# Softmax sums as three bfloat16 parts, and the second batch normed over six heads by way of DRAM

## The edit

Sums: `psums` has one buffer instead of two. Its top 16 bits are read in place as a bfloat16 part (every second 16-bit place); VectorE subtracts this part, GpSimd takes the same part off the rest, and TensorE sums the three parts in bfloat16, four query tiles at a time. The sum of the first half of the queries comes at the end of its own head, that of the second half in the next head, after the first product with v. The first block of `psums` is copied with a causal select instead of a product with ones.

Norm: the eight tiles of the second batch are normed and turned in heads 6, 9, 10, 10, 11, 12, 13 and 13. Each goes through a single buffer (`xnorm`) and a pair of buffers (`turned`) to DRAM. After the projections in head 14 four loads of 1 MB bring it back into `xt_lo` and `xt_hi`. The statistics move from heads 2 to 9 into heads 1 to 4, two tiles to a head.

```diff
-LN_HEAD, LN_STATS, LN_ROOT = 14, 2, 11
+LN_PLACES = [(6, 1), (9, 1), (10, 1), (10, 5), (11, 1), (12, 1), (13, 1), (13, 5)]
+LN_STATS, LN_ROOT = 1, 4
...
-    EXTRA.setdefault((LN_STATS + t, 8), []).insert(0, ("st1", t))
+    EXTRA.setdefault((LN_STATS + t // 2, 8), []).insert(0, ("st1", t))
+    head, gap = LN_PLACES[t]
+    EXTRA[(head, gap)], EXTRA[(head, gap + 2)] = [("xn", t)], [("ln", t)]
...
-    return (x[0] + s[0] + early[0] + c[0] + x[1] + s[1] + early[1] + c[1] + v + x[2] + s[2] + total + o[0] + late[0]
-            + k[0] + x[3] + c[2] + o[1] + x[4] + s[3] + late[1] + o[2] + x[5] + k[1] + c[3] + o[3] + x[6] + s[4] + o[4]
-            + o[5] + x[7] + c[4] + o[6] + o[7] + x[8])
+    return (x[0] + s[0] + early[0] + c[0] + x[1] + s[1] + early[1] + c[1] + v + x[2] + s[2] + o[0] + late[0]
+            + k[0] + x[3] + c[2] + total[1] + o[1] + x[4] + s[3] + late[1] + o[2] + x[5] + k[1] + c[3] + o[3] + x[6] + s[4] + o[4]
+            + o[5] + x[7] + c[4] + o[6] + o[7] + total[0] + x[8])
...
# SyncE, in the loop over heads
+                for t in [t for t in range(NT) if LN_PLACES[t][0] == h]:
+                    sp.wait_ge(bank_read, EMPTIED[JOB[LN_JOB[t]]])
+                    for i in range(2):
+                        sp.dma_start(turned_d[i][:, :, t * P:(t + 1) * P], turned[i][:, :, :].bitcast(F32)
+                                     ).then_inc(turned_stored, 16)
+                if h == H - 2:
+                    sp.wait_ge(bank_filled, JOB[(h, "q", 1)] + 1)
+                    sp.wait_ge(turned_stored, 16 * 2 * NT)
+                    for half in range(2):
+                        pos = slice(half * 512, half * 512 + 512)
+                        for i, dst in enumerate((xt_lo, xt_hi)):
+                            sp.dma_start(dst[:, :, pos].bitcast(F32), turned_d[i][:, :, pos]).then_inc(turned_in[half], 16)
...
# TensorE
-            def sum_probs(i, h):
-                pe.wait_ge(p_added, (h + 1) * ADDS)
+            def sum_probs(i, h, half):
+                pe.wait_ge(psums_left_2, 2 * h + half + 1)
                 dst = bank(i)
-                for t in range(NT):
-                    last = mm(dst[:, t:t + 1], psums[:, h % 2, t * P:(t + 1) * P], ones[:, :], start=True, stop=True)
+                for t in range(4):
+                    q = slice(t * P, (t + 1) * P)
+                    all_q = slice((4 * half + t) * P, (4 * half + t + 1) * P)
+                    mm(dst[:, t:t + 1], leading(psums[:, all_q]), ones_b[:, :], start=True, stop=False)
+                    mm(dst[:, t:t + 1], leading(psums_1[:, q]), ones_b[:, :], start=False, stop=False)
+                    last = mm(dst[:, t:t + 1], psums_2[:, q], ones_b[:, :], start=False, stop=True)
...
-                            pe.wait_ge(bank_read, EMPTIED[JOB[LN_JOB[4 * n + 3]]])
+                            pe.wait_ge(turned_in[n], 32)
...
# ScalarE
-                        if n > 1:
-                            act.wait_ge(bank_filled, JOB[LN_JOB[n - 2]] + 1)
+                        if n:
+                            act.wait_ge(turned_stored, 16 * 2 * n)
...
# VectorE: half 0 ahead of the bias of unit 3, half 1 after the bias of unit 1 of the next head
+            def split_sums(h, half):
+                dve.wait_ge(p_added, h * ADDS + (11 if half else 4))
+                if h or half:
+                    dve.wait_ge(bank_filled, (sum_job(h, 0) if half else sum_job(h - 1, 1)) + 1)
+                own = psums[:, half * 512:half * 512 + 512]
+                v.tensor_tensor(psums_1[:, :], own, leading(own), ALU.subtract).then_inc(psums_left_1, 1)
...
# GpSimd: half 0 at the end of unit 2, half 1 at the end of unit 0 of the next head
+                if u in (0, 2) and h:
+                    pool.wait_ge(bank_filled, sum_job(h - 1, u // 2) + 1)
...
-                    p.tensor_tensor(psums[:, h % 2, 0:P], pr(0, 0, P), ones[:, :].to_broadcast([P, P]), ALU.mult
-                                    ).then_inc(p_added, 1)
+                    p.affine_select(out=psums[:, 0:P], in_=pr(0, 0, P), compare_op=ALU.is_ge, fill=0.0, base=0,
+                                    pattern=[[1, P]], channel_multiplier=-1).then_inc(p_added, 1)
...
+            def split_sums(h, half):
+                pool.wait_ge(psums_left_1, 2 * h + half + 1)
+                p.tensor_tensor(psums_2[:, :], psums_1[:, :], leading(psums_1[:, :]), ALU.subtract
+                                ).then_inc(psums_left_2, 1)
```

More of the change, by code:

```diff
@@ L66, in w_of @@
     return WEIGHTS.index((batch, kind, i))
-LN_HEAD, LN_STATS, LN_ROOT = 14, 2, 11
+LN_PLACES = [(6, 1), (9, 1), (10, 1), (10, 5), (11, 1), (12, 1), (13, 1), (13, 5)]
+LN_STATS, LN_ROOT = 1, 4
 L2_STATS, L2_ROOT, L2_NORM, L2_HEAD = 18, 26, 27, 28
 EXTRA = {
-    (LN_HEAD, 1): [("xn", 0), ("xn", 1)], (LN_HEAD, 2): [("ln", 0)], (LN_HEAD, 3): [("xn", 2), ("ln", 1)],
-    (LN_HEAD, 4): [("xn", 3), ("ln", 2)], (LN_HEAD, 5): [("xn", 4), ("ln", 3)], (LN_HEAD, 6): [("xn", 5), ("ln", 4)],
-    (LN_HEAD, 7): [("xn", 6), ("ln", 5)], (LN_HEAD + 1, 0): [("xn", 7), ("ln", 6)], (LN_HEAD + 1, 1): [("ln", 7)],
     (LN_ROOT, 8): [("var1", 0)], (LN_ROOT + 1, 4): [("root1", 0)], (LN_ROOT + 1, 8): [("norm1", 0)],
@@ L95, in steps @@
     if h == HEADS:
-        return ([("pv", u - LAG) for u in range(LAG)] + [("sum", 0)] + [("out", t) for t in range(NT)])
+        return ([("pv", u - LAG) for u in range(LAG)] + [("sum", 1)] + [("out", t) for t in range(NT)])
     more = h < HEADS - 1
@@ L101, in steps @@
     o = [[("out", t)] if h else [] for t in range(NT)]
-    total = [("sum", 0)] if h else []
+    total = [[("sum", 0)], [("sum", 1)] if h else []]
     s = [[("qk", u)] for u in range(NU)]
@@ L107, in steps @@
         early, late = [[], []], q
-    elif h == LN_HEAD + 1:
-        early, late = [q[0], []], [[], q[1]]
     else:
         early, late = q, [[], []]
-    return (x[0] + s[0] + early[0] + c[0] + x[1] + s[1] + early[1] + c[1] + v + x[2] + s[2] + total + o[0] + late[0]
-            + k[0] + x[3] + c[2] + o[1] + x[4] + s[3] + late[1] + o[2] + x[5] + k[1] + c[3] + o[3] + x[6] + s[4] + o[4]
-            + o[5] + x[7] + c[4] + o[6] + o[7] + x[8])
+    return (x[0] + s[0] + early[0] + c[0] + x[1] + s[1] + early[1] + c[1] + v + x[2] + s[2] + o[0] + late[0]
+            + k[0] + x[3] + c[2] + total[1] + o[1] + x[4] + s[3] + late[1] + o[2] + x[5] + k[1] + c[3] + o[3] + x[6] + s[4] + o[4]
+            + o[5] + x[7] + c[4] + o[6] + o[7] + total[0] + x[8])
 PRELUDE = ([(-1, "q", 0), (-1, "k", 0), (-1, "q", 1), (-1, "k", 1)] + [(-1, "v", j) for j in range(NT // 2)])
@@ L142, in rope_hooks @@
         for n in range(2):
-            found[4 if h == LN_HEAD + 1 and n else 3 + n if late else 1 + n].append((h, "q", n))
+            found[3 + n if late else 1 + n].append((h, "q", n))
             if h % REP == REP - 1:
@@ L158, in w_hooks, with sum_job @@
     if h < HEADS - 1 and (h + 1) % (2 * REP) == 0:
-        found[3 if h == LN_HEAD + 1 else 2] = w_of("v", (h + 1) // REP)
+        found[2] = w_of("v", (h + 1) // REP)
         found[4] = w_of("v", (h + 1) // REP + 1)
     return found
+def sum_job(h, half):
+    return JOB[(h + half, "sum", half)]
 def w_done(k):
@@ L184, in block_kernel @@
 def block_kernel(nc, x, w, wo, bo, cosines, sines, negslopes, reach_near, reach_far, ident_in, token_in, spare_in,
-                 slot_ids_in, expert_ids_in, earlier_in, router, weight, scale, masks, rows_d, out):
+                 slot_ids_in, expert_ids_in, earlier_in, router, weight, scale, masks, rows_d, turned_d, out):
     ctx = ExitStack()
@@ L210, in block_kernel @@
         ones = sb("ones", [P, 1])
+        ones_b = sb("ones_b", [P, 1], BF16)
         minus_half = sb("minus_half", [P, 1])
@@ L220, in block_kernel @@
         r0 = place[0]
-        xnorm = sb("xnorm", [P, 2, D])
+        xnorm = at(place[0], "xnorm", [P, D])
+        turned = [sb("turned_lo", [P, DC, P], F32R), sb("turned_hi", [P, DC, P], F32R)]
         bo_t = sb("bo_t", [P, D])
@@ L271, in block_kernel @@
         p_lo = sb("p_lo", [P, S_SLOTS, 1024], F32R)
-        psums = sb("psums", [P, 2, T])
+        psums = sb("psums", [P, T])
+        psums_1 = sb("psums_1", [P, 512])
+        psums_2 = sb("psums_2", [P, 512], BF16)
         probs_end = place[0]
@@ L280, in block_kernel @@
         far = sb("far", [P, 7 * P])
-        p0 = probs_end - 8192
+        p0 = probs_end - 7168
         w_first = at(p0, "w_first", [P, DC * DH])
@@ L323, in block_kernel, with leading @@
         work = ctx.enter_context(nc.psum_tensor("work", [P, 2, 512], F32))
+        def leading(ap):
+            return ap.bitcast(BF16).rearrange("p (n a) -> p n a", a=2)[:, :, 1]
         weight_ps = score_ps[:, :, :].rearrange("p a n -> p (a n)")
@@ L340, in block_kernel @@
         ln_turned, ln_hi, ln_lo = sem("ln_turned"), sem("ln_hi"), sem("ln_lo")
+        turned_stored, turned_in = sem("turned_stored"), [sem(f"turned_in{i}") for i in range(2)]
```

(61 more changed lines are left out.)

## What the kernel has to compute

```python
q = rope((ln(x) @ Wq)...)          # 16 heads of 128
k, v = rope((ln(x) @ Wk)...), ...  # 4 groups, each shared by 4 heads
scores = (q @ k.T + alibi) / sqrt(128)
scores = 30 * tanh(scores / 30)
probs = softmax(where(causal, scores, -inf))
x = x + (probs @ v) @ Wo + bo
...
x = x + expert_of(top1(softmax(ln(x) @ router.T)))(ln(x)) * top1_weight
```

## Baseline

| what | before |
|---|---|
| median time | 1195.78 us |
| profiled execution: its time, its span | 1195.59 us, 1193.8 us |
| granted TensorE clock, mean | 0.981 |
| TensorE busy | 1116.9 us (94%) |
| VectorE busy | 938.6 us (79%) |
| GpSimd busy | 832.1 us (70%) |
| ScalarE busy | 646.9 us (54%) |

### One profiled run, no edit

The page is one execution under the profiler, slowest core; times in us unless marked ns, Lnnn a source line. Parts: engine busy times, 40 slices in busy tenths (PEclk is TensorE's granted clock), DMA queues, the critical chain, the costliest instruction groups (busy, mean ns, idle before and its releaser), DMA issues. The chain is left out here.

```text
span 1193.8 us, 15854 instructions
## 1 busy us (share of the span) xinstructions
PE 1116.9 (94%) x5551; PEld 890.3 (75%) x5551; DVE 938.6 (79%) x1250; ACT 646.9 (54%) x833; POOL 832.1 (70%) x839
## 2 busy tenths in 40 slices
PE   4989999999999998889999999999999988779996
PEld 4878888888888887788888888888887777344443
DVE  7778888885888997758888888688887777877773
ACT  3476566664666666545666666556676655311110
POOL 3697888785878885587888888667976555135552
PEclk9999999999999998999999999999999999889998
DMA  5020000001000000000200000100000207758871
GB/s 194 19 90 26 27 18 19 18 27 37 18 18 27 19 19 18 18 27 19 96 28 18 26 19 27 27 19 18 27 19 18 80 9 296 316 205 307 305 275 38
DMA packets 31150, 84.63 MB, mean 71 GB/s; under 512 B 6871, under 2 KB 7383, under 8 KB 26848
## 3 DMA queue, kind: packets, MB, share of 16 engines
q1 hardware_dynamic: 22416, 66.23, 16.5%
q0 software_dynamic: 7168, 12.60, 3.1%
q10 hardware_dynamic: 1488, 4.78, 1.0%
HBM read 79.40 MB, written 16.78 MB: 81 GB/s over the span
## 5 line engine op out<-in xcount | busy, mean ns | idle before, releaser
L1355 POOL TENSOR_TENSOR psums<-psums,probs 128x512 f32<-128x512 f32 (+3 forms) x256 | 265.7, 1038 | 74.7 <-ACT probs L761 60.3
L758 ACT ACTIVATE probs<-probs 128x1024 f32<-128x1024 f32 (+1 forms) x160 | 155.9, 975 | 177.8 <-DVE probs L990 177.3
L996 DVE TENSOR_TENSOR p_lo<-probs,p_hi 128x1024 fp32r<-128x1024 f32 (+1 forms) x160 | 194.9, 1218 | 19.7 <-ACT p_hi L771 19.0
L1037 DVE SCALAR_TENSOR_TENSOR acc<-work,rinv,acc 128x512 f32<-128x512 f32 x248 | 179.6, 744 | 31.7 <-PE work L489 31.1
L771 ACT ACTIVATE p_hi<-probs 128x1024 fp32r<-128x1024 f32 (+1 forms) x160 | 155.0, 969 | 68.3 <-POOL probs L1345 48.0
L761 ACT ACTIVATE probs<-probs 128x1024 f32<-128x1024 f32 (+1 forms) x160 | 156.2, 976 | 5.2
L487 PE MATMUL ctx_ps<-p_hi,v_hi 128*128 128x512 f32 (+3 forms) x384 | 131.4, 342 | 7.6 <-DVE p_lo L996 7.3
L487 PE MATMUL work<-xt_hi,w_hi 128*128 128x512 f32 x320 | 129.7, 405 | 6.3 <-DVE xt_lo L1018 4.2
L487 PE MATMUL score_ps<-q_hi,k_hi 128*128 128x512 f32 (+3 forms) x384 | 133.4, 348 | 0.3 <-POOL k_lo L1333 0.3
L488 PE MATMUL score_ps<-q_lo,k_hi 128*128 128x512 f32 (+3 forms) x384 | 133.3, 347 | 0.0
L489 PE MATMUL score_ps<-q_hi,k_lo 128*128 128x512 f32 (+3 forms) x384 | 133.2, 347 | 0.0
(11 more groups left out here) (148 smaller groups left out, 2383.6 us busy)
## 6 DMA issues: line engine op xcount, KB each, us to landing
mask<-masks_dram SPq DMA_DIRECT2D x32, 1024.0 KB, 8.5
w_in<-w_dram SPq DMA_DIRECT2D x45, 256.0 KB, 2.7
wo_in<-wo_dram SPq DMA_DIRECT2D x32, 256.0 KB, 2.7
rows_scratch<-acc SPq DMA_DIRECT2D x2, 2048.0 KB, 8.4
rows_scratch<-late_rows ACTq DMA_DIRECT2D x2, 2048.0 KB, 15.7
acc<-x_dram SPq DMA_DIRECT2D x1, 2048.0 KB, 8.4
acc<-x_dram SPq DMA_DIRECT2D x6, 256.0 KB, 6.0
weight_t<-weight_dram SPq DMA_DIRECT2D x1, 1024.0 KB, 5.2
```

Source lines behind the costliest of these rows:

```text
L758: f(probs[:, s, 0:w_], probs[:, s, 0:w_], ACT.Tanh, scale=1.0 / (TANH_CAP * DH ** 0.5)).then_inc(tanhed, 1)
L996: v.tensor_tensor(p_lo[:, s, 0:w_], probs[:, c % P_SLOTS, 0:w_], p_hi[:, s, 0:w_].bitcast(F32), ALU.subtract).then_inc(p_split_lo, 1)
L1037: v.scalar_tensor_tensor(out=to, in0=work[:, i % 2, :], scalar=rinv[:, t:t + 1], in1=tile, op0=ALU.mult, op1=ALU.add).then_inc(bank_read, 1)
L1355: p.tensor_tensor(sums, sums, a, ALU.add).then_inc(p_added, 1)
```

## Measured

Run time went up by 7.7%.

The kernel became slower: 1287.51 us (1285.02 to 1292.97) against 1195.44 us (the median of before with a fourth run in it), a ratio of 1.077 with a 95% interval of 1.0722 to 1.0817. The profiled execution took 1289.31 us, its span is 1287.4 us and its mean granted clock 0.966.

A forecast was written before the change was run, and what follows sets the result against it. The prediction took TensorE to bound the kernel where the change acts. Sums -8 us, norm -9 us and tail +2 us made -15 us: 1181 us, range 1166 to 1199.

The forecast's parts named there:

- TensorE's saving: Row sums on TensorE: 24 bfloat16 passes at 0.06 us, 1.4 us for 1.84; 0.4 us less per head, 13 us in all.
- about 8 us of the saving: Row sums: of 13 us saved on TensorE about 8 count, as VectorE and GpSimd pay the split and waits return some.
- The norm, counted at 9 us of gain: Second batch's norm and turns, spread over six heads: 8 us idle and about 4 us of clock to regain; 9 us counted.
- the way through DRAM has most of a head in which to land: Norm of the second batch: the DRAM trip has most of a head; the eight turns leave bubbles of perhaps 0.3 us each.
- the clock: During the second batch's norm the granted clock falls to 0.89 and 0.94, worth about 4 us more.
- The tail: End of the kernel: loses about 2 us to the longer chain of the last sum.
- dear bfloat16 passes: Row sums: strided-weight bfloat16 passes cost 115 ns like float32, 29 us more, kernel about 1215 us; slower given 0.14.

## Afterwards

### Why the prediction was wrong

The prediction was 1181 us, faster; the kernel took 1287.51 us instead of 1195.44.

The main cause is the sums, not the norm: with the norm changed alone the kernel took 1206.44 us, so the sums, put on top of it, cost another 81 us although TensorE spends 1.24 us less on them in each of 32 heads. Two things make up 71 of these 81 us, and each was shown by taking it away. The first is where the short jobs stand in the fixed order: with the first half's sum put behind the next head's scores, and GpSimd's split of Wo ahead of its part of the second half, the kernel took 1247.78 us with all the work kept, 39.7 us less. The second is the work that the split gives to VectorE and GpSimd: with both subtractions cut from 512 to 32 columns as well, it took 1216.55 us, another 31.2 us less. Cutting the subtractions without moving the jobs gave 46.8 us, so the two overlap: where the order is bad, added work costs more.

Step by step:

- **TensorE's saving was put too small, in the right direction.** I took 0.06 us for a bfloat16 pass from ten weight loads of the routing, and 0.4 us saved in a head. A pass took 25 ns and the saving is 1.24 us. Those loads lie under products with 32 to 128 moving columns, which set their pace; the sums move one column. They were not the only bfloat16 loads either, and the trace of before held the right price in eight others, which move 32 columns and start 25 ns apart:

```profile
1049.41 0.35 PE L632 MATMUL ctx_ps<-one_hot,ones_bf 128*128 128x32 bf16 x8
1049.61 0.18 PE L633 MATMUL ctx_ps<-hot_before,ones_bf 128*128 128x32 bf16 x1
```

- **That about 8 us of the saving would come through because the split is paid elsewhere: this is the step that failed.** In its place stand the 81 us. I added up loads, found VectorE near 95% and GpSimd above 90%, and gave a discount for waits. But the sums were a cover as well as a cost. Before, their 1.84 us lay over or behind GpSimd's split of Wo's low part, which in 22 of 31 heads was done less than 1.84 us ahead of the output projection. The change takes the cover away and puts a 1 to 2 us job of GpSimd ahead of that split, so the output projection waits 38.3 us over the kernel. The sum at the end of the head puts a new wait ahead of the next scores: it needs the bank of the last output tile but one, which VectorE empties late, 29.7 us of waits, and until then the scores, which need no such bank, stand still. TensorE can no longer run ahead of VectorE over the end of a head, and the 2.8 us that VectorE is busy longer become a longer head, 29.01 us for 26.58, with no engine full. In that head either remedy is enough: with the two jobs moved it takes 26.57 us, with VectorE at 94% and GpSimd at 97%; with the subtractions cut and no job moved, 27.00 us. So a full engine was not the bound there; it was the order together with the added work.
- **The norm, counted at 9 us of gain, cost 10 us.** The step that failed is "the way through DRAM has most of a head in which to land". It holds for the four heads with one tile. The two others take two tiles through one buffer: there ScalarE stands about 2.5 us until the first tile's store has landed, VectorE waits for what ScalarE does next, and TensorE stands 5.1 and 5.2 us at the turn of the second tile. From one load of Wo to the next, head 10 took 35.2 us with the norm alone changed and 27.3 us before, and head 13 35.0 for 24.9. These 18.1 us eat up the 15.0 us by which heads 14 and 15, freed of the norm, became shorter. Of the other 7 us 4.7 lie in heads 1, 4 and 5, among those that took over the statistics and the roots made from them; how they arise no run shows. Nor did the clock come back: the mean granted clock was 0.974 with the norm alone and 0.981 before.
- **The tail** is near in size: from the last head's load of Wo to the end it took 202.6 us for 201.6, 1 us and not 2.
- **The way to the other side that I named, dear bfloat16 passes, was the wrong one.** It would have shown as TensorE's own time. TensorE's busy time is 1118.9 us after and 1121.9 with the norm alone; its idle time is 168.5 and 81.9 us.

What stays open. TensorE's busy time is only 3 us less than with the norm alone, though the sums save 40 us (1.24 us in 32 heads), so its other products took longer by about as much. The mean granted clock fell from 0.974 to 0.966; what part of the 81 us is the clock's was not parted from the waits. With both jobs moved and both subtractions cut, 10 us above the norm alone are left. In eleven heads of the second batch, which have no norm, the two kernels are level (325.7 and 326.6 us); three heads that turn one tile each, 6, 9 and 12, took 91.9 and 80.8 us, which is about these 10 us. In these heads the sum of the second half now stands between the turn of the norm's tile and the second output tile, which so has to take the PSUM bank of the turn, and TensorE waits until VectorE has read it for the tile's low part, 2.6 to 3.0 us at five of the eight turns (here the kernel with the jobs moved and the subtractions cut):

```profile
PE work L518 <- DVE turned_lo L1176: 13.7, 6, 3.0
```

With the norm alone such a wait is seen once, 1.0 us. So a third job stands in a bad place; no run moved it, so this cause is read from the trace and not shown by a run. Nor did a run give `psums` its second buffer back with the new sums: the 36.5 us that GpSimd waits for the one buffer fall on the ten heads that project keys or values, and what they cost is not known. And none of these kernels is faster than the norm alone, so TensorE's saving of 40 us came through in none.

### What to carry to other kernels

Before a job on the bound engine is shortened or moved, look at what its time covers: which other engine ends just when it does. In a fixed order shared by all engines, a short job that needs a late buffer costs the long one behind it the wait, though that one doesn't need the buffer: here 29.7 us of waits. Work that is moved from a full engine to two nearly full ones is priced by running the new order, not by the sum of their shares.

### What the runs showed of the hardware

A bfloat16 pass with 128 x 128 weights and one moving column costs 25 ns, against 115 ns for a float32 pass, whether the weights are taken from every second 16-bit place (`psums`, `psums_1`) or lie side by side (`psums_2`, every third pass): all start 25 ns apart. The Trainium skill, in "TensorE: Matmul & The Clock Gate", section "Weight-path perf modes — Fast Weight Load (FWL) and DoubleRow", says that the faster load applies to 128 weights that aren't float32, packed or strided; the trace agrees, with 25 ns for both.

Subtractions of VectorE and GpSimd whose inputs all lie in SBUF stand in each other's way. Alone GpSimd's split takes 1.03 us, its median in after is 2.02; VectorE's 1.22 us split of 1024 columns of probabilities takes over 2 us in 15 of 128 cases, with the norm alone in 3 (timeline of after):

```profile
762.34 1.30 POOL L1362 TENSOR_TENSOR w_lo<-w_in,w_hi 128x512 fp32r<-128x512 f32 x1
762.43 2.29 DVE L1033 TENSOR_TENSOR p_lo<-probs,p_hi 128x1024 fp32r<-128x1024 f32 x1
763.58 2.04 POOL L1440 TENSOR_TENSOR psums<-psums 128x512 bf16<-128x512 f32 x1
```

VectorE starts 0.09 us behind GpSimd's subtraction and ends 1.08 us after that one has ended; GpSimd's next one, begun meanwhile, ends 0.90 us after VectorE. Each takes about its own time once the other is done, as if they took turns. It is so throughout the trace of after: 41 of GpSimd's 64 splits began while VectorE's split of the probabilities ran, and every one of these ended 0.90 us after VectorE, 1.95 to 2.04 us long. Of the other 23, which began beside no operation of VectorE or beside one with an input in PSUM, 22 took 1.03 to 1.04 us. The mean of the 1024-wide split rose from 1310 to 1473 ns over the kernel. The Trainium skill, in "SBUF — State Buffer", section "Who interferes with whom", says that an instruction of VectorE with two inputs in SBUF contends with one of GpSimd that reads SBUF, and calls the ports that they share an exclusive lock; the rows agree, with 2.29 us for 1.22. So part of what GpSimd's split costs is paid on VectorE, which leads the chain there.
